# Second attention: two PSUM banks for the scores instead of three, and two for the decays instead of one

**Trace summary.** How to read it: one execution, slowest core, us unless ns; L and a number is a source line. 1 busy time by engine, 2 the same in 40 slices (tenths; PEclk the granted TensorE clock), 3 DMA queues, 4 the chain that set the end, 5 groups by cost and what they waited for, 6 DMA issues and landing times. The chain is left out here.

```text
span 3511.3 us, 74362 instructions
## 1 busy us (share of the span) xinstructions
PE 2906.4 (83%) x23225; PEld 2256.6 (64%) x23226; DVE 2547.2 (73%) x7087; ACT 2033.3 (58%) x4998; POOL 1296.5 (37%) x1569
## 2 busy tenths in 40 slices
PE   5999999999999954999973787777777877628998
PEld 3777777777777743799962565565565656516777
DVE  4999999999999869433336787777877778764444
ACT  3777777777777730455543666666665766523443
POOL 0000000000000021577764676666756666615430
PEclk7999999999999987999985898889988889868999
DMA  3101001011001121111132000000000000021111
GB/s 92 32 28 30 29 29 31 28 31 30 28 31 28 31 79 39 33 47 47 46 81 58 1 2 2 2 1 2 2 2 2 1 2 2 22 82 40 39 38 30
DMA packets 97822, 103.72 MB, mean 30 GB/s; under 512 B 22800, under 2 KB 73104, under 8 KB 96928
## 3 DMA queue, kind: packets, MB, share of 16 engines
q1 hardware_dynamic: 84720, 74.08, 7.2%
q0 software_dynamic: 12832, 26.31, 2.7%
HBM read 78.32 MB, written 22.02 MB: 29 GB/s over the span
## 5 line engine op out<-in xcount | busy, mean ns | idle before, releaser
L567 ACT ACTIVATE PN<-duo,nmax 128x512 f32<-128x512 f32 (+3 forms) x1024 | 526.1, 525 | 297.9 <-DVE nmax L451 294.8
L1620 DVE TENSOR_SCALAR PT<-duo 128x384 int32<-128x384 int32 (+1 forms) x768 | 413.4, 592 | 232.8 <-PE duo L1810 225.1
L451 DVE CUSTOM_DVE_ANT_0 duo<-duo,maskW 128x512 f32<-128x512 f32 (+3 forms) x1024 | 474.8, 514 | 21.4 <-PE duo L633 21.2
L1697 ACT ACTIVATE PT<-PT 128x384 f32<-128x384 f32 (+1 forms) x768 | 373.5, 553 | 188.8 <-DVE PT L1620 187.9
L244 POOL TENSOR_TENSOR rstd<-mv,half 128x4 f32<-128x4 f32 x32 | 32.5, 1014 | 1072.7 <-DVE mv L228 1072.6
L632 PE MATMUL duo<-KH,QS 128*128 128x256 f32 (+2 forms) x1024 | 386.4, 388 | 6.4 <-DVE QS L440 2.9
L647 PE MATMUL duo<-ident,PN 128*128 128x128 f32 x2560 | 348.8, 275 | 1.3 <-DVE PT L474 1.3
L647 PEld LDWEIGHTS duo<-ident,PN 128*128 128x128 f32 x2560 | 288.7, 141 | 68.1 <-issue 45.7
L1518 POOL TENSOR_TENSOR PT<-PT,Dg 128x256 f32<-128x256 f32 x256 | 195.8, 765 | 340.6 <-ACT PT L1697 340.2
L474 DVE COPY PT<-duo 128x512 f32<-128x512 f32 x384 | 261.6, 681 | 79.1 <-PE duo L647 77.9
L633 PE MATMUL duo<-KL,QS 128*128 128x256 f32 (+2 forms) x1024 | 316.7, 325 | 0.0
(11 more groups left out here) (377 smaller groups left out, 7266.7 us busy)
## 6 DMA issues: line engine op xcount, KB each, us to landing
RS<-recd SPq DMA_DIRECT2D x256, 128.0 KB, 2.9
rows<-hn_h SPq DMA_DIRECT2D x32, 256.0 KB, 2.3
yg<-ffn SPq DMA_DIRECT2D x32, 256.0 KB, 3.5
W<-in_w SPq DMA_DIRECT2D x3, 1792.0 KB, 12.7
X<-in_x SPq DMA_DIRECT2D x16, 256.0 KB, 5.5
Y<-in_w SPq DMA_DIRECT2D x2, 2048.0 KB, 9.9
out<-X SPq DMA_DIRECT2D x16, 256.0 KB, 2.3
hg<-rows,idx POOLq DMA_INDIRECT x136, 2.6
```

Of the source, the lines that this page charges most:

```text
L451: ins = nc.vector.tensor_tensor_reduce(out=tile, in0=tile, in1=maskW[:, (NT - 1 - i) * P:S], scale=-1.0, scalar=-MASKED, op0=ALU.add, op1= ...
L567: ins = act.activation(PN[:, h % 4, pc:pc + (i + 1) * P], bank[(3 * h + k) % SRING][:, c:c + (i + 1) * P], ACT.Exp, bias=nmax[:, h % 2, i: ...
L1620: nc.vector.tensor_scalar(PT[:, h % PRING, c:c + w].bitcast(I32), bank[(3 * h + k) % SRING][:, m:m + w].bitcast(I32), 0x7FFFFFFF, None, AL ...
L1697: act.activation(pt, pt, ACT.Square, bias=POW_EPS * QUARTER, scale=QUARTER).then_inc(s_p, 1)
```

**Starting point.**

- median of three runs: 3508.37 us (3501.8 to 3515.51)
- profiled execution, its own time: 3512.99 us
- its span in the profile: 3511.3 us
- busy over the span: TensorE matmul, VectorE, ScalarE, GpSimd: 83%, 73%, 58%, 37%
- 2400 to 2600 us: TensorE busy, granted clock: 149.69 of 200 us, 0.87
- 2400 to 2600 us: VectorE, ScalarE, GpSimd busy: 154.29, 129.63, 130.61 us

**Task.**

```python
log_g = jax.nn.log_sigmoid(qkvgr[..., 3 * C:])
log_G = jnp.cumsum(log_g, axis=1).transpose(0, 2, 1)
S = jnp.einsum('bhtd,bhsd->bhts', Q, K)
Tm = DEG * jnp.log(jnp.abs(S) + EPS) + jnp.log(scale)      # DEG = 2
Z = Tm + log_G[..., :, None] - log_G[..., None, :]
Z = jnp.where(mask, Z, -jnp.inf)                           # causal
P = jnp.exp(Z - Z_rowmax)
norm = jnp.sum(P, axis=-1)
O = jnp.einsum('bhts,bhsd->bhtd', P, V)
y = O / norm[..., None]
```

**Modification.** The ring of score banks goes from three to two, so that score tile n waits for the reading of tile n - 2 instead of n - 3. Bank 2 becomes a second decay bank beside bank 3; head h uses the bank h % 2, and its decays wait for ScalarE's exponential of head h - 2 instead of h - 1.

```diff
-            QRING, PRING, DRING, SRING = 4, 8, 4, 3
+            QRING, PRING, DRING, SRING = 4, 8, 4, 2
...
-            DECAY, OWN, EARLY = bank[3:6]
+            DECAYS, OWN, EARLY = bank[2:4], bank[4], bank[5]
...
-                        act.activation(Dg[:, h % DRING, :], DECAY, ACT.Exp).then_inc(s_de, 1)
+                        act.activation(Dg[:, h % DRING, :], DECAYS[h % 2], ACT.Exp).then_inc(s_de, 1)
...
                     def decay(b, par, h, first):
 
+                        DECAY = DECAYS[h % 2]
                         pe.wait_ge(s_g, b + 1)
                         if not first:
-                            pe.wait_ge(s_de, b * H1 + h)
+                            pe.wait_ge(s_de, b * H1 + h - 1)
...
                         if h + 1 < H1:
-                            decay(b, par, h + 1, False)
+                            decay(b, par, h + 1, first and h == 0)
```

**After the run.** Change in run time: +5.1%.

The changed kernel takes 3682.72 us (3675.23 to 3687.41, four runs) beside 3505.09 us (3501.71 to 3515.51) for the kernel before on the same chip. The ratio is 1.051, with a 95% interval of 1.0492 to 1.0528: slower by 178 us. That is outside the range of the prediction, on the side that it forecast.

The account below looks back on a forecast made before the run. No engine is full in the second attention; TensorE and VectorE wait for each other. Stops of 68 + 50 us less about 60 us from the decays gave +58 us, so 3566 us, range 3490 to 3640.

Parts of the forecast that it names:

- the mechanism: Second attention: each head's third score tile needs its first tile's bank, so TensorE stops until VectorE has taken that one.
- The sum: Whole kernel: 118 us lost at the third score tiles, about 60 us back from the decays, +58 us.
- The step that counted the stop in full only in a third of the heads: Third score tile: 0.75 us in about 90 of 256 heads, 0.3 us in the other 166; 118 us.
- The term for the heads in which VectorE waits: Third score tile, about 90 of 256 heads: the 0.75 us counts in full, 68 us.
- The term that failed: Third score tile, other 166 heads: only VectorE's own gap before it counts, by estimate 0.3 us, 50 us.
- the lost lead: Where VectorE is late, TensorE can no longer finish a head's scores and go on to the values; no size given.
- The step that gave about 60 us back from the decays: Decay matmuls: with two banks the wait for ScalarE's exponential vanishes, about 66 us over 256 heads, about 60 counted.
- The strongest way to the other side: Third-tile stop falls into TensorE's waits for VectorE, only the decay wait goes: about 3445 us; faster by over 0.5%: 0.15.

**Why the prediction was wrong, and where it was right.**

The direction and the mechanism were right: with two score banks the third tile of a head needs the bank of that head's first, and TensorE stops there. Two score banks alone, with the decays left as they were, took 3691.98 us (ratio 1.0536), and the full change 3682.72 us (ratio 1.051). The main cause of the 178 us is this stop: it is met in all 256 heads, for 280.0 us in the trace, where the kernel before stood 10.2 us for score banks. The sum was 58 us, a third of what was measured, and both of its terms failed: the stop was put at 118 us, and two score banks alone cost 190 us (beside 3502.16 us for the kernel before in that comparison); the decays were to give back 60 us, and beside two score banks they gave some 9 us, if anything.

**The step that counted the stop in full only in a third of the heads.** The prediction priced the stop at 0.75 us and took it in full for the 90 heads in which VectorE waits for scores, and at 0.3 us, an estimate, for the other 166: 68 + 50 us. The price of one stop was nearly right: in one head of the trace TensorE's next work came 0.88 us later, 0.61 us of standing and 0.27 us because four matmuls in one group became two groups. The term for the heads in which VectorE waits held as well: in the kernel before these are heads 0, 1, 3, 4 and 11 of the 16 of a sequence (and, in 9 of 16 sequences, head 8), and with two score banks alone those five became longer by 73 us over 16 sequences. The term that failed is the other one: the other eleven heads became longer by 116 us, where the prediction had 50 us. What counted was not who waits in the old trace, but that TensorE works in one order, so that values, projections, decays and the next scores all stand behind the stop. The prediction said that no engine is full; that is true of the average, and not of every head. In heads 4, 5, 7, 8, 9 and 11 TensorE was busy 18.19 of 18.24 us a sequence in the kernel before, whether VectorE waited there (as in head 4, the first line) or not (as in head 5, the second); the columns are window, length, then the busy time of TensorE's matmuls and weight loads, VectorE, ScalarE and GpSimd with their instructions, the granted clock, and the DMA's share and GB/s:

```profile
2506.50:2508.80 2.30, 2.30 (x23) 1.55 (x20) 1.79 (x4) 2.30 (x6) 0.22 (x1) 1.00 0.00 0
2508.80:2511.80 3.00, 3.00 (x30) 2.39 (x27) 2.85 (x7) 3.00 (x8) 2.38 (x3) 1.00 0.00 0
```

There was no idle time into which the stop could fall. In the changed kernel these six heads took 23.32 us, 0.85 us a head more, so there the full price is paid every time: 5.08 us a sequence, 81 us over 16 sequences, out of 10.9 x 16 = 175 us. With the next head's decays put into the gap the kernel took 3574.81 us, 108 us less, and these six heads came back to 19.85 us.

**What the prediction left out: the price where VectorE is late.** It named the lost lead but gave it no term; this is a part of the 116 us. In heads 12 to 15 VectorE has its long chains for the next sequence, and TensorE now stands 1.77, 2.64 and 2.32 us on average at the third tile of heads 12, 14 and 15, with all that is queued behind it. Heads 12 to 15 went from 21.49 to 24.62 us, 50 us over 16 sequences. (Heads 0 to 3 account for 29 us more, and heads 6 and 10 for 15 us.) Head 15 in the timeline of the kernel before (start, length, engine, line):

```profile
2340.18 1.01 PE L1810 MATMUL duo<-QS,KG 128*128 128x512 f32 x4
...
2341.13 1.52 PE L1788 MATMUL duo<-PT,Vd 128*32 128x128 f32 x48
...
2342.75 1.60 DVE L1620 TENSOR_SCALAR PT<-duo 128x512 int32<-128x512 int32 x3
...
2345.43 0.79 PE L1755 MATMUL duo<-ident,ET 16*128 16x16 f32 x10
...
2346.15 0.91 PE L1810 MATMUL duo<-QS,KG 128*128 128x512 f32 x4
```

The same heads in the kernel after, from the third tile of head 14 on:

```profile
2394.96 0.51 PE L1811 MATMUL duo<-QS,KG 128*128 128x256 f32 x2 [2.75 <-DVE PT L1620]
2395.39 1.20 PE L1780 MATMUL duo<-PT,U 128*32 128x128 f32 x32
...
2397.74 1.09 PE L1811 MATMUL duo<-QS,KG 128*128 128x512 f32 x2
...
2401.04 0.79 PE L1811 MATMUL duo<-QS,KG 128*128 128x256 f32 x2 [2.20 <-DVE PT L1620]
...
2401.76 2.79 PE L1789 MATMUL duo<-PT,Vd 128*32 128x128 f32 x48
...
2405.87 1.02 PE L1755 MATMUL duo<-ident,ET 16*128 16x16 f32 x10
2406.83 0.67 PE L1811 MATMUL duo<-QS,KG 128*128 128x512 f32 x2
```

The values of head 15 (L1788 before, L1789 after) used to run before VectorE reached this head's scores at 2342.75; now they start after the second stop, and take 2.79 us instead of 1.52 us. The reason for that length is the clock. The columns of these windows are those above, with the granted clock third from the end; first heads 14 and 15 of the kernel before, then stretches of the kernel after from head 14 on:

```profile
2333.04:2340.18 7.14, 3.96 (x52) 3.37 (x50) 7.01 (x19) 2.57 (x6) 4.84 (x6) 0.78 0.00 1
2340.18:2346.15 5.97, 3.97 (x78) 3.39 (x75) 4.09 (x9) 3.09 (x5) 1.48 (x3) 0.98 0.01 3
```

```profile
2391.55:2394.96 3.41, 0.66 (x7) 0.28 (x4) 3.31 (x11) 0.62 (x2) 2.63 (x3) 1.00 0.00 0
...
2396.50:2397.74 1.24, 1.24 (x16) 1.22 (x13) 1.24 (x4) 0.12 (x1) 1.05 (x2) 0.50 0.00 0
2397.74:2401.04 3.30, 1.10 (x6) 0.48 (x3) 3.23 (x8) 0.62 (x1) 1.36 (x2) 0.50 0.00 0
2401.04:2406.83 5.79, 5.79 (x73) 4.80 (x73) 0.96 (x2) 2.47 (x5) 2.41 (x3) 0.53 0.01 3
```

After the stop of 2.75 us in head 14 TensorE was granted half its speed, the lower of its two levels, from 2396.50 on, and nearly all of head 15's work was done at that level (0.50 and 0.53). Before, the low clock fell into head 14 (0.78), and head 15 ran at 0.98. Over 15 sequences head 15's mean clock went from 0.87 to 0.60, and TensorE's busy time in it from 4.09 to 6.80 us. With the values put ahead of the third tile in heads 2, 6, 10, 14 and 15, where the stop lasts 1.0 us or more, the kernel took 3623.43 us, 59 us less, head 15's mean clock was 0.83 and its time 9.41 us instead of 11.34 us.

**The step that gave about 60 us back from the decays.** The wait itself vanished as foretold. But the total of a wait is not what its removal brings. With two decay banks and three score banks (the bank found by letting both parts of the values overwrite each other in one, which gives another output), the kernel took 3484.43 us, ratio 0.9944: about 18 us of the 65.0 us. TensorE's wait for VectorE's sums rose from 98.4 to 112.0 us, and 16.8 us stayed at the decays behind another step of ScalarE. Beside two score banks it brings less: with those alone and one decay bank the decays waited 0.5 us in all, since the stop already holds TensorE behind ScalarE. The times with one and with two decay banks, 1.0536 and 1.051 of the kernel before, differ by some 9 us and have overlapping intervals.

**The strongest way to the other side**, 3445 us, supposed that the stop would fall into time in which TensorE waits for VectorE anyway. That holds in part: the values' wait for VectorE's sums, 98.4 us before, is 1.2 us after, and heads 13 and 14 together even became about 1 us a sequence shorter. It is far from enough.

With both moves at once (decays into the gap, values ahead of the third tile) the kernel took 3558.07 us, so 125 us come back by the order of TensorE's work alone, with the banks as in the change. The remaining 57 us (beside 3500.72 us for the kernel before in that comparison) are not settled: they lie in heads 12 and 15, in which TensorE still stands at the third tile, but no run shows that this stop is all of them.

**What to carry to other kernels.**

Count how many tiles an engine writes in one go per turn: where the ring holds fewer, the last of them waits for the reader of the first in the same turn, and all that the engine has queued behind it waits too, in every turn. Price such a stop for each turn, not for those in which the old trace shows the reader idle, and look separately at the turns in which the reader comes late, because there the stop is as long as the reader's delay, and here the clock was low for the work behind it. Look in each turn whether the engine that will stop has any idle time: a busy share over many turns hides those in which it has none. The total of a wait in the trace is not what its removal brings; here 65.0 us of waiting were worth 18 us.

**What the runs showed of the hardware.**

In the head that was followed in the trace, splitting a group of four matmuls by a wait cost 0.27 us on top of the wait (0.89 us in one group, 0.66 + 0.50 us in two), which the prediction had not counted.

The stop that comes in nearly every head did not move the clock. In heads 4, 5, 8 and 9 the changed kernel stopped 0.61 us on average, and the granted clock stayed 1.00, its upper level, in each of the 15 sequences after the first. After the stop of 2.75 us in head 14 of one sequence its mean was 0.91 over the next 1.54 us of work, and then 0.50, its lower level. The Trainium skill, in "TensorE: Matmul & The Clock Gate", section "A second HAM failure mode: psum-queue depth-cycling", tells of frequent short idle times between groups of matmuls that make the clock swing; for stops of 0.61 us this trace does not show it.
